# One pool of three score buffers for maxima and transposed scores, used in turn

### What does this kernel compute?

```python
def attn(embedded):                      # heads: 16 of 8 features, s = 512
    q, k, v = (heads(embedded @ W.T + b) for W, b in (Wq, bq), (Wk, bk), (Wv, bv))
    qk = einsum('bhqd,bhkd->bhqk', q, k) / sqrt(s)
    p = softmax(qk, axis=-1) * triu(ones((s, s)), k=0)
    x = embedded + einsum('bhqk,bhkd->bhqd', p, v)
    return layernorm(x) * gamma + beta
def ffn(x):                              # ternary_linear normalises x by its rms
    return ternary_linear(gelu(ternary_linear(x, w_up)), w_down)
x = x + layernorm(attn(layernorm(x)))
x = x + layernorm(ffn(layernorm(x)))
```

### What was edited?

The three pairs of banks become one list `score`. Maxima and transposed scores take them in a rotation, M0, T0, M1, T1 and so on, and a matmul pair waits for whichever reader last used its buffer. There are 64 items in a turn and three buffers, so at two places (T6 and T22) an item takes the second oldest buffer and not the oldest, and the rotation ends a turn as it began it. For all other items of a full turn, the maxima of unit s take the buffer of the transposed scores of s-2, and the transposed scores of s that of the maxima of s-1. The order of instructions on TensorE stays: maxima, then transposed scores. The feed-forward set-up and the turn after the last attention use the same buffers under the new names.

```diff
+def slot_table():
+    order, slots = [0, 1, 2], {}
+    for s in range(UNITS):
+        for kind in "MT":
+            n = order.pop(1 if (kind, s) in SKIP else 0)
+            order.append(n)
+            slots[kind, s] = n
+    assert order == [0, 1, 2]
+    return slots
+SKIP = (("T", 6), ("T", 22))
+SLOT = slot_table()
+ITEMS = [(kind, s) for s in range(UNITS) for kind in "MT"]
...
-        scoresT = [ctx.enter_context(nc.psum_tensor(f"scoresT{n}", [P, 2, S], F32)) for n in range(2)]
-        scores = ctx.enter_context(nc.psum_tensor("scores", [P, 2, S], F32))
+        score = [ctx.enter_context(nc.psum_tensor(f"score{n}", [P, 2, S], F32)) for n in range(3)]
...
-        def early(b, u):
-            return b.reg is None and b.offset == 0 and u < LEAD
-        def max_banks(b, u):
-            return scoresT[1] if early(b, u) and u % 2 else scores
+        def held_before(turn, kind, s):
+            n = ITEMS.index((kind, s))
+            for back in range(1, 2 * len(ITEMS)):
+                k, m = ITEMS[n - back] if back <= n else ITEMS[n - back + len(ITEMS)]
+                at = turn if back <= n else turn.plus(-1)
+                there = has(at, "attend") if k == "T" else units_of_max(at, m)
+                if SLOT[k, m] == SLOT[kind, s] and there:
+                    return at, k, m
+                if back == n + len(ITEMS):
+                    return None
+        def score_free(pe, turn, kind, s):
+            before = held_before(turn, kind, s)
+            if before and before[1] == "T":
+                wait(pe, sm["exp_done"], before[0], UNITS, before[2] + 1)
+            elif before:
+                b, u = units_of_max(before[0], before[2])
+                wait(pe, sm["max_done"], b, UNITS, u + 1)
...
 # score_unit
-                    pe.wait_ge(sm["ffT_copied"], 1)
                     pe.wait_ge(sm["one_rows_in"], DMA * 4)
-                    wait(pe, sm["max_done"], b, UNITS, LEAD)
...
-                wait(pe, sm["exp_done"], b, UNITS, s - 1)
+                score_free(pe, b, "T", s)
-                    last = nc.tensor.matmul(scoresT[s % 2][:, hp, :], ...
+                    last = nc.tensor.matmul(score[SLOT["T", s]][:, hp, :], ...
...
 # max_unit
-                if early(b, u):
-                    if u == 1:
+                    if b.reg is None and b.offset == 0:
                         pe.wait_ge(sm["ffT_copied"], 1)
-                    wait(pe, sm["max_done"], b, UNITS, u - 1)
-                else:
-                    wait(pe, sm["max_done"], b, UNITS, u)
+                score_free(pe, i, "M", s)
-                    last = nc.tensor.matmul(max_banks(b, u)[:, hp, :], ...
+                    last = nc.tensor.matmul(score[SLOT["M", s]][:, hp, :], ...
```

More of the change, by code:

```diff
@@ L373, in setup_ff @@
                     for t in range(FT):
-                        last = nc.tensor.transpose(scoresT[0][:, n, t * P:(t + 1) * P],
+                        last = nc.tensor.transpose(score[0][:, n, t * P:(t + 1) * P],
                                                    ff_nat[:, n, t * P:(t + 1) * P], ident[:, :])
@@ L381, in score_unit, with max_unit @@
                 if s == 0 and b.reg is None and b.offset == 0:
-                    pe.wait_ge(sm["ffT_copied"], 1)
                     pe.wait_ge(sm["one_rows_in"], DMA * 4)
-                    wait(pe, sm["max_done"], b, UNITS, LEAD)
                 if s % 16 == 0:
                     wait(pe, sm["shift_loaded"], b, 4 * DMA, 2 * DMA * (s // 16 + 1))
-                wait(pe, sm["exp_done"], b, UNITS, s - 1)
+                score_free(pe, b, "T", s)
                 for hp in range(2):
                     r = ROW_TILE * hp
-                    last = nc.tensor.matmul(scoresT[s % 2][:, hp, :], k_rows[b.buf][r:r + ROWS_M, pair, kt * P:(kt + 1) * P],
+                    last = nc.tensor.matmul(score[SLOT["T", s]][:, hp, :], k_rows[b.buf][r:r + ROWS_M, pair, kt * P:(kt + 1) * P],
                                             q_rows[b.buf][r:r + ROWS_M, pair, :], start=True, stop=True)
                 last.then_inc(sm["scoresT_ready"], 1)
-            def max_unit(b, u):
+            def max_unit(i, s):
+                b, u = units_of_max(i, s)
                 pair, qt = u // T, u % T
@@ L398, in max_unit @@
                     wait(pe, sm["rows_loaded"], b, 4 * DMA, 4 * DMA)
-                if early(b, u):
-                    if u == 1:
+                    if b.reg is None and b.offset == 0:
                         pe.wait_ge(sm["ffT_copied"], 1)
-                    wait(pe, sm["max_done"], b, UNITS, u - 1)
-                else:
-                    wait(pe, sm["max_done"], b, UNITS, u)
+                score_free(pe, i, "M", s)
                 for hp in range(2):
                     r = ROW_TILE * hp
-                    last = nc.tensor.matmul(max_banks(b, u)[:, hp, :], q_rows[b.buf][r:r + ROWS, pair, qt * P:(qt + 1) * P],
+                    last = nc.tensor.matmul(score[SLOT["M", s]][:, hp, :], q_rows[b.buf][r:r + ROWS, pair, qt * P:(qt + 1) * P],
                                             k_rows[b.buf][r:r + ROWS, pair, :], start=True, stop=True)
@@ L459, in body @@
                     if units_of_max(i, s):
-                        max_unit(*units_of_max(i, s))
+                        max_unit(i, s)
                     if has(i, "attend"):
@@ L505, in body @@
                             f = s - 27
-                            to = scoresT[f // 2][:, f % 2, :]
+                            to = score[f // 2][:, f % 2, :]
                             if has(i, "attend"):
@@ L554, in setup_ff @@
                 act.wait_ge(sm["ffT_done"], 1)
-                nc.scalar.copy(upT[:, :], scoresT[0][:, 0, :])
-                nc.scalar.copy(downT[:, :, :], scoresT[0][:, 1, :].rearrange("p (t d) -> p t d", t=FT)
+                nc.scalar.copy(upT[:, :], score[0][:, 0, :])
+                nc.scalar.copy(downT[:, :, :], score[0][:, 1, :].rearrange("p (t d) -> p t d", t=FT)
                                ).then_inc(sm["ffT_copied"], 1)
@@ L618, in body @@
                                 wait(act, sm["up_ready"], post, FT, FT // 2)
-                                nc.scalar.activation(hT[:, 0:2, :], scoresT[0][:, :, :], ACT.Gelu)
+                                nc.scalar.activation(hT[:, 0:2, :], score[0][:, :, :], ACT.Gelu)
                                 wait(act, sm["up_ready"], post, FT, FT)
-                                nc.scalar.activation(hT[:, 2:4, :], scoresT[1][:, :, :], ACT.Gelu
+                                nc.scalar.activation(hT[:, 2:4, :], score[1][:, :, :], ACT.Gelu
                                                      ).then_inc(sm["gelu_done"], 1)
@@ L665, in body @@
                         wait(act, sm["summed"], i, STEPS, s // 2 - RING // 2 + 1)
-                        nc.scalar.activation(probs[s % RING][:, :, :], scoresT[s % 2][:, :, :], ACT.Exp,
+                        nc.scalar.activation(probs[s % RING][:, :, :], score[SLOT["T", s]][:, :, :], ACT.Exp,
                                              scale=INV_SQRT_S).then_inc(sm["exp_done"], 1)
@@ L787, in body @@
                         wait(dve, sm["scores_ready"], b, UNITS, u + 1)
-                        nc.vector.tensor_reduce(neg_max[:, 2 * (u // T):2 * (u // T) + 2, u % T], max_banks(b, u)[:, :, :],
+                        nc.vector.tensor_reduce(neg_max[:, 2 * (u // T):2 * (u // T) + 2, u % T], score[SLOT["M", s]][:, :, :],
                                                 AX_X, ALU.max, negate=True).then_inc(sm["max_done"], 1)
```

### Where does the old version spend its time?

One profiled execution on the slowest core, in us unless ns is written; L12 is line 12 of the kernel. 1 busy time (PEld: TensorE's weight loads), 2 busy tenths in 40 slices (PEclk: granted clock), 3 DMA queues, 4 the chain that ended last, 5 costly groups with the idle time before them and its releaser, 6 DMA issues.

```text
span 1258.6 us, 27339 instructions
## 1 busy us (share of the span) xinstructions
PE 923.5 (73%) x8941; PEld 381.6 (30%) x8941; DVE 847.6 (67%) x1496; ACT 842.4 (67%) x1234; POOL 704.5 (56%) x1273
## 2 busy tenths in 40 slices
PE   2567678788787678768878687877887787778723
PEld 0212223233332323224232333323242332324212
DVE  3687877777677577747768476775767677774131
ACT  2136677777777577756778577675777777677742
POOL 5413374757566484735757365664747565645543
PEclk9999999999999899978999899998899999998977
DMA  3441415150513305140241504123040503200000
GB/s 97 99 89 35 111 28 107 30 103 20 109 38 79 68 27 113 33 104 19 61 86 34 97 19 108 38 78 68 27 102 24 119 15 90 39 27 3 25 9 9
DMA packets 100659, 75.12 MB, mean 60 GB/s; under 512 B 8488, under 2 KB 100392, under 8 KB 100520
## 3 DMA queue, kind: packets, MB, share of 16 engines
q1 hardware_dynamic: 100528, 73.36, 25.8%
HBM read 39.19 MB, written 34.08 MB: 58 GB/s over the span
## 4 chain that ended last, share of the span: by engine, by line
PE 43%; DVE 29%; issue 13%; ACT 10%; POOL 2%; DMA 1%; ACTq 0%; SPq 0%; DVEq 0%; POOLq 0%
DVE neg_max L788 20%; PE scores L407 9%; PE sums L423 7%; PE sums L431 6%; PE scoresT L390 4%; PE misc L481 4%; ACT probs L666 3%; PE sums L426 3%; PE misc L513 2%; PE misc L437 2%; DVE z L730 2%; PE misc L527 2%; PE misc L523 1%; ACT L666 1%; PE misc L496 1%
## 5 line engine op out<-in xcount | busy, mean ns | idle before, releaser
L788 DVE TENSOR_REDUCE neg_max<-scores 128x2 f32<-128x1024 f32 x500 | 611.0, 1222 | 226.1 <-PE scores L407 224.1
L666 ACT ACTIVATE probs<-scoresT 128x1024 f32<-128x1024 f32 x512 | 510.8, 1023 | 101.8 <-PE scoresT L390 101.1
L902 POOL TENSOR_SCALAR_AFFINE_SELECT diag<-probs 128x256 f32<-128x256 f32 x512 | 213.1, 418 | 352.9 <-ACT probs L666 301.4
L407 PE MATMUL scores<-k_rows,q_rows 48*128 48x512 bf16 x1000 | 202.1, 401 | 171.8 <-DVE neg_max L788 158.9
L390 PE MATMUL scoresT<-q_rows,k_rows 50*128 50x512 bf16 x1024 | 201.8, 392 | 73.7 <-ACT probs L666 40.5
L423 PE MATMUL sums<-probs,one_only 128*32 128x512 f32 (+3 forms) x2048 | 199.1, 462 | 5.0 <-POOL diag L902 4.9
L407 PEld LDWEIGHTS scores<-k_rows,q_rows 48*128 48x128 bf16 x1000 | 48.4, 93 | 382.1 <-DVE neg_max L788 326.5
L431 PE MATMUL sums<-probs,v_one 128*32 128x128 f32 (+2 forms) x1536 | 128.1, 407 | 0.0
L426 PE MATMUL sums<-diag,v_only 128*32 128x128 f32 x2048 | 107.8, 283 | 0.0
L426 PEld LDWEIGHTS sums<-diag,v_only 128*32 128x32 f32 x2048 | 68.0, 115 | 78.9 <-issue 68.4
L390 PEld LDWEIGHTS scoresT<-q_rows,k_rows 50*128 50x128 bf16 x1024 | 51.2, 95 | 104.7 <-ACT probs L666 65.7
(11 more groups left out here) (142 smaller groups left out, 1231.8 us busy)
## 6 DMA issues: line engine op xcount, KB each, us to landing
part_dram<-parts SPq DMA_DIRECT2D x192, 128.0 KB, 2.3
q_rows<-part_dram SPq DMA_DIRECT2D x32, 384.0 KB, 5.7
k_rows<-part_dram SPq DMA_DIRECT2D x32, 384.0 KB, 8.8
x_in<-in_L_attn_embedded_dram SPq DMA_DIRECT2D x16, 256.0 KB, 3.0
xn_dram<-xn SPq DMA_DIRECT2D x16, 256.0 KB, 2.2
x_res<-in_L_attn_embedded_dram SPq DMA_DIRECT2D x16, 256.0 KB, 9.3
xn_res<-xn_dram SPq DMA_DIRECT2D x16, 256.0 KB, 9.6
out_dram<-o_sb SPq DMA_DIRECT2D x16, 256.0 KB, 2.4
```

What stands on the lines that cost most here:

```text
L407: last = nc.tensor.matmul(max_banks(b, u)[:, hp, :], q_rows[b.buf][r:r + ROWS, pair, qt * P:(qt + 1) * P], k_rows[b.buf][r:r + ROWS, pair, ...
L666: nc.scalar.activation(probs[s % RING][:, :, :], scoresT[s % 2][:, :, :], ACT.Exp, scale=INV_SQRT_S).then_inc(sm["exp_done"], 1)
L788: nc.vector.tensor_reduce(neg_max[:, 2 * (u // T):2 * (u // T) + 2, u % T], max_banks(b, u)[:, :, :], AX_X, ALU.max, negate=True).then_inc ...
L902: nc.gpsimd.affine_select(out=diag[s % RING][:, :, :], in_=probs[s % RING][:, :, kt * P:(kt + 1) * P], compare_op=ALU.is_ge, fill=0.0, bas ...
```

### What were the times without the change?

| | before |
|---|---|
| median of 3 runs | 1254.68 us (1254.3 to 1260.2) |
| profiled execution, its own time | 1261.09 us |
| span in the trace | 1258.6 us |
| TensorE matmul (PE) busy | 923.5 us, 73% |
| VectorE (DVE) busy | 847.6 us, 67% |
| ScalarE (ACT) busy | 842.4 us, 67% |
| GpSimd (POOL) busy | 704.5 us, 56% |
| reduces of the maxima, L788, 500 | 611.0 us, 1222 ns each |
| exponentials, L666, 512 | 510.8 us, 1023 ns each |

### Faster or slower?

About level: a run takes 0.44% more time than it did.

| | before | after |
|---|---|---|
| median of 20 runs each | 1257.2 us (1251.37 to 1263.01) | 1263.7 us (1253.03 to 1275.53) |
| ratio to before | | 1.0044, 95% interval 1.0023 to 1.0066 |
| profiled execution, own time / span | 1261.09 / 1258.6 us | 1253.03 / 1250.5 us |
| PE / DVE / ACT busy | 923.5 / 847.6 / 842.4 us | 932.3 / 840.7 / 841.3 us |

The kernel became 0.4% slower, where 5% faster was forecast; the forecast gave the same time a chance of 0.06. The profiled execution of the changed kernel is its quickest of the 20, so the two traces cannot show the 0.4%; they show where the waits went.

The account below looks back on a forecast made before the run. The prediction took the loop of score matmul and reduce over one pair of banks as the limit, with no engine saturated. Savings of 56 and 30 us less 20 gave about 65 us, so 1190 us, range 1140 to 1235.

Parts of the forecast that it names:

- one quiet stretch: Part of the full turns, from 612.22 us, where score matmul and reduce took 1.71 us a unit, 3.42 for two.
- a loop of 3.42 us for two units: With one pair of banks for the maxima, the next score matmuls wait until the reduce has read the last: 1.71 a unit.
- 0.22 us for all 256 pairs: Two units of the score loop fall from 3.42 to 3.20 us; over 256 pairs that saves 56 us.
- The 30 us for VectorE's other work: VectorE's other work, so far added to the loop, can hide in 0.74 us idle per pair: an estimated 30 us saved.
- The 20 us given back: VectorE follows ScalarE more closely by one unit, and pairs with other TensorE work gain nothing: an estimated 20 us lost.
- the strongest way to the other side: ScalarE's bursts hold up the maxima, stalls reach every engine, the clock falls further: about 1270 us; slower had chance 0.08.

### Why was the prediction wrong?

**Main cause.** The change swaps two waits on the same in-order engine, and neither of them sets most of a full turn. Before, the maxima of a unit waited for the last reduce and the transposed scores for the exponential two units back; now the other way round. TensorE's time in these waits went from 199.4 us (158.9 for reduces, 40.5 for exponentials) to 193.0 us (67.6 and 125.4). The exponentials show what sets the turn. From the first exponential of a turn to that of the next, 72.0 us before, ScalarE works for 52.3 us and is idle for 19.7 (mean of turns 1 to 12 in the trace): 5.3 waiting for transposed scores, 13.0 for other products of TensorE, 1.1 for GpSimd. In 15 of the 32 units, 26.8 us of the turn, it is idle for 0.1 us or less. With the change it waits 6.1 us for transposed scores and 12.1 for the other products: 0.8 more and 0.9 less, and the turn takes 71.94 us against 72.01.

Runs on the chip separate the gain from the loss. With the new waits (those of the change) units 5 to 13 gain 1.1 us a turn and units 14 to 21, where the transposed scores now wait for the reduce, lose 1.1. With the old waits (those of the kernel before) put back in units 0 to 2 and 13 to 21 the loss was gone (-0.02), the gain stayed (-1.78), and the kernel took 0.9942 (0.9908 to 0.9977) of the time before. With the new waits there alone the loss stayed (+0.74), the gain was gone (-0.16), and the ratio was 1.0242 (1.0211 to 1.0272); with the whole change it was 1.0044. The two ratios also hold 6.3 and 9.1 us of a later first exponential, which belong to mixing the waits and not to the change. Which part of the program the remaining 0.4% lies in is not shown: the traced execution of the changed kernel was 10.7 us quicker than its median.

**The step that failed: one quiet stretch was multiplied by 256.** The prediction read a loop of 3.42 us for two units in a quiet stretch, forecast 3.20 with the change, and counted 0.22 us for all 256 pairs. The loop was read nearly rightly: the pair took 3.47 before and takes 3.26 after. But a turn of 72 us has 16 pairs, 4.5 us each, so most pairs are not limited by that loop, and the wait it removes left TensorE's matmuls idle only 179 times in 512 units. The size of the error is shown by halving the keys that the reduce of the old kernel reads: the reduces became 272 us shorter in total, the kernel 39 us, and turns 1 to 12 together 10.6 us. Even with a reduce of 0.69 us in place of 1.22 a full turn was almost as long (71.1 us): TensorE's wait for reduces fell from 158.9 to 66.0 us and that for exponentials rose from 40.5 to 76.0, and of the 2.7 us a turn won in units 5 to 13, 1.26 were lost in 22 to 31 and 0.94 in 0 to 4, the latter to the clock in the down projection. The same run shows that score waits are not without effect, most of all while the pipeline fills: the first exponential came 7.8 us earlier and turn 0 was 7.1 us shorter.

**The 30 us for VectorE's other work** were not there. VectorE's idle time before the reduces did not shrink (224.1 and 229.6 us).

**The 20 us given back were too little, and mostly for another reason.** They stood for VectorE following ScalarE more closely and for pairs with other TensorE work. As the strongest way to the other side, with 1270 us, the prediction named ScalarE's bursts, which now hold up the maxima. The maxima do wait, 108.4 us in all for exponentials, but that wait alone costs little: when the changed kernel reduces half of the keys, the maxima wait even longer (129.4 us), and the loss in units 14 to 21 is gone (-0.13 us a turn instead of +1.07). What costs there is the other new wait, 60.1 us in all of transposed scores waiting for a reduce (13.7 with the short one). The prediction had it only as a term of its loop, not as a delay to ScalarE. It is plainest in units 18 to 20, which lose 0.96 us a turn with the change, 0.62 with the new waits only in units 0 to 2 and 13 to 21, nothing (-0.08) with the old waits there, and nothing (-0.27) with the new waits and the short reduce. In the changed kernel (L436 scores for the maxima, L421 transposed scores, L591 normalisation, L695 exponentials):

```profile
594.38 1.65 ACT L591 ACTIVATE a_out<-a_out,rs_b 128x128 f32<-128x128 f32 x4
...
594.57 0.39 PE L436 MATMUL score<-k_rows,q_rows 48*128 48x512 bf16 x2 [0.31 <-ACT probs L695]
595.37 0.39 PE L421 MATMUL score<-q_rows,k_rows 50*128 50x512 bf16 x2 [0.41 <-DVE neg_max L817]
...
597.91 0.39 PE L436 MATMUL score<-k_rows,q_rows 48*128 48x512 bf16 x2 [0.30 <-ACT probs L695]
598.72 0.39 PE L421 MATMUL score<-q_rows,k_rows 50*128 50x512 bf16 x2 [0.41 <-DVE neg_max L817]
...
601.05 1.02 ACT L695 ACTIVATE probs<-score 128x1024 f32<-128x1024 f32 x1 [0.80 <-PE score L421]
```

The same exponential in the kernel before (L666):

```profile
609.39 1.02 ACT L666 ACTIVATE probs<-scoresT 128x1024 f32<-128x1024 f32 x1 [0.52 <-PE scoresT L390]
```

The maxima wait for an exponential, the next transposed scores then wait for a reduce, and in the end ScalarE itself is idle 0.80 us where it was 0.52. That the loss lies in these units and needs the long reduce is shown by the runs; this chain is read from one turn.

After the GELU the new wait is seen too, but no cost of it is shown. In the kernel before, TensorE runs the scores for the maxima (L407) inside the stall, and only the transposed scores (L390) wait; L481 is the down projection:

```profile
633.98 0.39 PE L407 MATMUL scores<-k_rows,q_rows 48*128 48x512 bf16 x2
636.64 0.39 PE L390 MATMUL scoresT<-q_rows,k_rows 50*128 50x512 bf16 x2 [2.28 <-ACT probs L666]
636.97 2.05 PE L481 MATMUL misc<-downT,hT 128*128 128x128 f32 x16
```

In the changed kernel, whose ScalarE loads a table, makes the GELU and loads a table again, the maxima wait as well; L510 is the down projection:

```profile
622.88 1.28 ACT L644 ACT_TABLE_LOAD   x1
...
624.18 1.91 ACT L644 ACTIVATE hT<-up_sb 128x2048 f32<-128x2048 f32 x1
...
626.11 1.28 ACT L695 ACT_TABLE_LOAD   x1
...
628.48 0.39 PE L436 MATMUL score<-k_rows,q_rows 48*128 48x512 bf16 x2 [2.64 <-ACT probs L695]
...
629.02 3.63 PE L510 MATMUL misc<-downT,hT 128*128 128x128 f32 x16
```

What units 0 to 4 lose, 0.74 us a turn, is for 0.59 this down projection at a lower clock, and with the old waits and the short reduce they lost 0.94. Putting the old waits back in units 1 and 2 alone (the two forced places of the rotation, named below, go with it) brought the ratio from 1.0044 to 0.9969 (0.9938 to 1.0000), but left the down projection slow in 9 turns; what made that kernel quicker stays open.

**Not a cause:** the two places where the rotation forces transposed scores to wait for the exponential just before. Without them the kernel measured 1.0041.

**What the rotation gave.** The Trainium skill, "Perfetto Trace Analysis", section "Matmuls", advises that independent matmul groups rotate through PSUM banks, so that reading one group out overlaps the matmuls of the next. The trace agrees as to the overlap (two reduces in 2.36 us without a gap), but here the time did not follow: 1.0044.

**Chains that the scores do not touch.** Units 26 to 28 took the same 6.5 us and unit 30 the same 5.56 us in before and after, whatever the scores did. In unit 30, with the GELU and its two table loads, ScalarE is idle for 0.06 us: its own work sets that time. In units 26 to 28 it waits 1.9 us for the up projection and works for the rest. No run shortened these chains, so what that would save is not shown.

### What carries over to other kernels?

A loop found in one stretch is worth its saving only in the units where its wait ends last: count those in the waits, then ask what would end last next, before multiplying. The idle time of the engine at the end of the chain, here ScalarE, tells it unit by unit: where there is none, the loop cannot be the limit. When buffers are pooled, write down for every matmul whose reader it will wait for: the wait does not vanish, it changes its owner, and on an in-order queue a late owner holds up everything behind it. Where two orders of waiting each win in some units, a rotation can mix them unit by unit, and the filling of the pipeline has to be costed too.

### What did the runs show of the hardware?

TensorE's granted clock fell to its lower level (1.2 of 2.4 GHz) for short stretches, and one block of work showed the cost: the 16 matmuls of the down projection after the GELU take 2.05 us at the full level and up to 3.78 at the lower. In the changed kernel TensorE did nothing from 625.90 to 628.40, and the granted clock was 1.00 there and 0.59 in the stretch that follows (span of the stretch; busy time of PE, PEld, DVE, ACT, POOL; clock; DMA):

```profile
625.90:628.40 2.50, 0.00 (x0) 0.00 (x0) 0.67 (x1) 2.47 (x4) 0.00 (x0) 1.00 1.12 175
628.40:632.60 4.20, 4.12 (x22) 3.64 (x22) 2.00 (x5) 2.57 (x6) 3.92 (x6) 0.59 1.15 165
```

In the kernel before, after 2.28 us of waiting, it stayed at 1.00:

```profile
636.60:640.50 3.90, 3.85 (x46) 2.66 (x46) 1.20 (x2) 3.35 (x6) 3.65 (x6) 1.00 1.14 178
```

The block took over 2.4 us in 3 of 16 turns before and in 10 after, and accounts for 9.1 us of TensorE's busy time (36.8 and 45.9 us for the 16 blocks). That this belongs to the change is not shown: the block was slow in 9 turns with the old waits in units 1 and 2, in 9 with them in units 0 to 2 and 13 to 21, and in 13 with the old waits everywhere and the short reduce. The traced execution of the kernel before was also one at a high clock: its mean granted clock was 0.940, which 30 of 39 other executions of that kernel did not reach (0.913 to 0.943, median 0.928); the traced one of the changed kernel had 0.918.
